# Light feed-forward branch: turns in two pairs with two result tiles between, and one block instead of three

## The chip, the cores and the metric

The kernel runs on one core of a Trainium2 chip. The metric is the time of one execution on the device in microseconds (us), the median of several runs. Its engines are TensorE (PE; its weight loads are PEld), VectorE (DVE), ScalarE (ACT) and GpSimd (POOL); SyncE (SP) issues most of the DMAs.

## What is computed

Four batches of 1024 rows of width 512, in float32:

```
x = x + attention(layernorm(x), ctx) @ Wo           # 8 heads of 64, 2048 context rows a batch
z = layernorm(x)
light  = gelu(rmsnorm(z) @ w1_l.T + b1_l) @ w2_l.T + b2_l          # hidden width 256, every row
scores = coor_descent(z @ routing_token)             # 50 rounds of a soft threshold over each batch
chosen = top 512 rows of each batch by scores
heavy  = gelu(rmsnorm(z[chosen]) @ w1_h.T + b1_h) @ w2_h.T + b2_h  # hidden width 2048
x = x + light, and x[chosen] += heavy
```

Every matrix product is made of three products of parts: an operand is split into a high part, as the matrix engine takes it, and a low part, the rest; high x high, low x high and high x low are summed in PSUM. "Upper half" and "lower half" below are these parts of a tile (names with `hi` and `lo`).

## The kernel before

Four stages run one after the other.

**Attention** (in `attend_and_project`), eight passes of projection and attention over half of the heads of one batch. POOL splits the heavy weights piece by piece meanwhile.

**Output projection** (`project_out`, in the same block). Eight chunks of 512 rows, each of four tiles of 128 rows. A tile is 12 products on PE. DVE adds the tile to x (L267) and, at the end of the chunk, takes the mean and the product with the routing token; ACT squares (L235); DVE works out the scale in six small steps (L283 to L297) and the scores (L299); ACT writes the normalised rows z (L245), which SP stores to `z_rows` (L187). Two x buffers and two z buffers alternate.

**Light branch and routing** (`light_and_route`, a second block). Eight chunks c of 512 rows. PE turns the four column pieces of z(c+1) (`turn`, four 128x128 transposes each, two PSUM banks alternate); ACT writes the upper half scaled by gamma (`turned_hi`, L1307), DVE the lower half (`turned_lo`, L1361). When all four are there PE makes the two hidden tiles (`hidden`, 12 products each). ACT applies gelu and writes its upper half (L1315, L1320), POOL the lower half (L1223). One chunk later PE makes four result tiles (`result`, 7 products each, the first of which adds the bias from a row kept in two parts); DVE adds each to x1 (`add_y`, L1369); SP stores the chunk and loads a piece of the heavy weights into the place that x1 leaves. PE's order is written out by hand:

```
hidden(c, 0)   hidden(c, 1)   turn(c + 1, 0)   turn(c + 1, 1)
result(c - 1, 0)   turn(c + 1, 2)   result(c - 1, 1)   turn(c + 1, 3)
result(c - 1, 2)   result(c - 1, 3)
```

The turn of piece n waits for the lower half of piece n - 2, since they share a bank. Between the DVE steps of a chunk lies the routing, cut into steps by a generator (`routing`): first the scores are turned and their maxima taken, then five groups ("bases") of ten rounds, the last of nine, a group to a chunk. Each group needs an exponential from ACT before it and a logarithm after it; ACT issues that exponential behind the upper half of the next chunk's last piece. After the rounds the chosen scores go to memory and back (L1349, L1231), DVE ranks the tokens of batch 0 in eight steps (`rank_tile`, L1108 to L1113), POOL scatters them to their places (L1134), loads the slots (L1241) and gathers the first 512 rows (L1247).

Before the first hidden tile PE waits for `bias_made` 4: ACT copies the bias row twice (L1329, L1330), behind its first exponential (L1324), and DVE subtracts (L1477).

**Heavy branch** (`heavy`, a third block). For each batch 16 stages: 12 products for a hidden tile and 48 for the result of the stage before, with four turns of the next batch in stages 10 to 13.

A block ends with a wait of all engines for each other. In the trace these waits stand at lines L347 and L1152, the `with` lines of the first and the second block.

Of the kernel before, what the change touches and what calls it, by code (L numbers as in the profile page):

```python
# [25 lines left out]
I32 = mybir.dt.int32  # L26
# [106 lines left out]
Programs = namedtuple("Programs", "sp act dve pe first_load first_split")  # L133
Buffers = namedtuple("Buffers", "light_w x1 x_in z w1_raw w2_raw rt junk xs o_raw raw_0 o_hi o_lo columns ps")
Attention = namedtuple("Attention", "x_lo wo_split scored all_scored maxed all_maxed pt_lo all_turned "
# [3 lines left out]
def project_out(nc, ctx, x, attT, rt, w1, w2, z_rows, scores, bufs, attention, consts):  # L139
# [12 lines left out]
    rt_loaded, w_is_hi, w_is_lo = sem("rt_loaded"), sem("w_is_hi"), sem("w_is_lo")  # L152
    o_loaded = [sem(f"o_loaded{u}") for u in range(2)]
    x_loaded = [sem(f"x_loaded{u}") for u in range(2)]
    o_is_hi, o_is_lo, projected, x1_done = (sem(n) for n in ("o_is_hi", "o_is_lo", "projected", "x1_done"))
    mean_done, along_done, squared, sd_done = (sem(n) for n in ("mean_done", "along_done", "squared", "sd_done"))
    scaling, scaled, z_done = (sem(n) for n in ("scaling", "scaled", "z_done"))
    z_stored = [sem(f"z_stored{u}") for u in range(2)]
# [4 lines left out]
    def on_sp(sp):  # L163
# [85 lines left out]
    def on_dve(dve):  # L249
# [12 lines left out]
        for c in range(LCHUNKS):  # L262
            u = c % 2
            dve.wait_ge(x_loaded[u], (c // 2 + 1) * 16)
            for t in range(TILE):
# [3 lines left out]
                                         accum_out=total[:, t:t + 1]).then_inc(x1_done, 1)  # L269
            dve.wait_ge(x1_done, (c + 1) * TILE)  # L270
# [28 lines left out]
            dve.tensor_tensor(scores[:, c * TILE:(c + 1) * TILE], along[:, :], rstd[:, :], ALU.mult)  # L299

    def on_pe(pe):
# [3 lines left out]
        for c in range(LCHUNKS):  # L305
# [7 lines left out]
            for t in range(TILE):  # L313
                if c >= 2:
# [5 lines left out]
                          for n in range(KT)]).then_inc(projected, 1)  # L320

# [21 lines left out]
def attend_and_project(nc, x, wq, wkv, wo, rt, w1_light, w2_light, ctxT, mask, xnT, w_split, attT, r_row, z_rows,  # L343
                       scores, w1_heavy, w2_heavy, w1_split, w2_split, consts):

    ident, eps = consts["ident"], consts["eps"]
    with ExitStack() as ctx:  # L347
# [5 lines left out]

        with ExitStack() as over_weights:
            o_hi, o_lo = (sb(n, [P, KT, CH], F32R, over_weights) for n in ("c_o_hi", "c_o_lo"))
            o_raw = sb("c_o_raw", [P, KT, CH], F32, over_weights)
# [10 lines left out]
        with ExitStack() as over_heads:  # L367
            light_w = [sb(name, shape, F32R, over_heads) for name, shape in (
                ("light_w1_hi", [P, KT, FL]), ("light_w1_lo", [P, KT, FL]),
                ("light_w2_hi", [P, ML, D]), ("light_w2_lo", [P, ML, D]))]  # L370
            x1 = sb("x1", [P, LCHUNKS, TILE, D], F32, over_heads)
            x_in, z = (sb(n, [P, 2, TILE, D], F32, over_heads) for n in ("c_x_in", "c_z"))
            w1_raw, w2_raw = sb("c_w1", [P, KT, FL], F32, over_heads), sb("c_w2", [P, ML, D], F32, over_heads)
# [3 lines left out]
                "gain", "shift")]  # L377
        ks = sb("b_ks", [P, HALF, M], F32R)
# [18 lines left out]
        raws = (raw_0, raw_1, raw_2)  # L397
        ps = ctx.enter_context(nc.psum_tensor("b_ps", [P, 8, CH], F32))
# [32 lines left out]
        PASSES = B * HALVES  # L431
        following = project_out(
# [4 lines left out]
                      piece_stored, (W_PIECES + HEAVY_PIECES) * 32), consts)  # L437
# [85 lines left out]
        def _(sp):  # L523
# [102 lines left out]
            following.sp(sp)  # L626
            sp.wait_ge(piece_stored, (W_PIECES + HEAVY_PIECES) * 32)

        @block.gpsimd
        def _(pool):  # L630
# [55 lines left out]
            for it in range(B * HALVES):  # L686
# [31 lines left out]
                for s in range(2):  # L718
                    pool.wait_ge(o_stored[s], it * 8 * 16 + 8 * 16)

        @block.scalar
        def _(act):
# [96 lines left out]
            following.act(act)  # L819

        @block.vector
        def _(dve):
# [112 lines left out]
            following.dve(dve)  # L935

# [139 lines left out]
    return light_w, x1  # L1076
# [808 lines left out]
```

## Time and profile before

| | |
|---|---|
| median of 3 runs | 2589.52 us (2589.26 to 2589.92) |
| the profiled execution | 2588.58 us |
| its span, first to last instruction | 2586.8 us |
| mean granted clock of TensorE | 0.984 |
| DVE, ACT, POOL busy | 78%, 68%, 28% |

The span is the time from the first to the last instruction of the profiled execution. An engine's idle time stands in brackets behind the instruction that ended it, with the instruction that released it. The granted clock is 1.0 at 2.4 GHz and 0.5 at 1.2 GHz. The profile names an operation by its output and its inputs; `d_` marks the light block's tiles, `e_` the heavy block's, `c_` the projection's.

### The profile page before, as it was taken

The page shows a single profiled execution, that of the slowest core. Times are in us where ns is not written, and L with a number is a line of the kernel's source. Part 1 is how long each engine was busy: PE and PEld are TensorE (multiplying, and loading weights), DVE is VectorE, ACT ScalarE, POOL GpSimd, SP SyncE. Part 2 cuts the span into 40 slices and gives each one's busy share as a digit, 9 for nine tenths or more (in the row PEclk, how much of TensorE's full clock was granted, in tenths as well). Part 3 has the DMA queues.
Part 4 walks back from the last instruction along what each step waited for, and adds up shares of the span by engine and source line. Part 5 has one row for each costly group of instructions (what it writes and reads, how often), then busy time and mean ns, then how long its engine had stood idle before and what let it go on. Part 6 is the DMA issues. An engine that isn't in the chain of part 4 may idle for free. (4 is left out here: it accounts for less than half of the span.)

```text
span 2586.8 us, 43298 instructions
## 1 busy us (share of the span) xinstructions
PE 2475.1 (96%) x15584; PEld 2198.1 (85%) x15584; DVE 2007.7 (78%) x3842; ACT 1752.5 (68%) x3168; POOL 717.2 (28%) x951
## 2 busy tenths in 40 slices
PE   7999999999999999999999999999999688899998
PEld 7899899889988998898899889988997476688886
DVE  7898899889988987898899789988987585642232
ACT  6888688778877886888688778877886552111110
POOL 1254133303431441243143313422440013330110
PEclk9999999999999999999999999999999799899999
DMA  5123232313232213222132313131129456310110
GB/s 218 45 61 97 97 106 39 104 59 105 46 114 80 49 42 132 93 43 68 67 106 42 115 50 101 46 113 53 45 32 318 166 209 204 111 50 1 49 33 17
DMA packets 119324, 227.97 MB, mean 88 GB/s; under 512 B 33443, under 2 KB 43715, under 8 KB 115013
## 3 DMA queue, kind: packets, MB, share of 16 engines
q1 hardware_dynamic: 98980, 173.73, 22.2%
q0 software_dynamic: 20080, 51.45, 6.5%
q8 instruction: 124, 2.03, 0.4%
q14 instruction: 92, 0.75, 0.1%
q10 hardware_dynamic: 48, 0.02, 0.0%
HBM read 164.14 MB, written 61.00 MB: 87 GB/s over the span
## 5 line engine op out<-in xcount | busy, mean ns | idle before, releaser
L848 DVE TENSOR_TENSOR b_ptlo<-b_ps,b_pthi 128x512 fp32r<-128x512 f32 x1024 | 658.2, 683 | 102.0 <-ACT b_pthi L745 89.8
L745 ACT ACTIVATE b_pthi<-b_ps 128x512 fp32r<-128x512 f32 x1024 | 594.6, 596 | 147.3 <-PE b_ps L1008 114.5
L1008 PE MATMUL b_ps<-ident,b_probs 128*128 128x128 f32 x4096 | 593.6, 273 | 4.0 <-DVE b_ptlo L848 2.1
L1023 PE MATMUL b_ps<-b_pthi,b_vs 128*128 128x256 f32 x2048 | 590.1, 314 | 7.3 <-DVE b_ptlo L848 7.3
L734 ACT ACTIVATE b_probs<-b_probs,b_lowest 128x1024 f32<-128x1024 f32 x512 | 585.4, 1144 | 4.8 <-DVE b_lowest L835 4.6
L1023 PE MATMUL b_ps<-b_ptlo,b_vs 128*128 128x256 f32 x2048 | 526.5, 282 | 0.0
L1008 PEld LDWEIGHTS b_ps<-ident,b_probs 128*128 128x128 f32 x4096 | 475.3, 140 | 42.9 <-issue 6.9
L1023 PEld LDWEIGHTS b_ps<-b_pthi,b_vs 128*128 128x128 f32 x2048 | 388.1, 190 | 15.5 <-DVE b_ptlo L848 10.7
L1023 PEld LDWEIGHTS b_ps<-b_ptlo,b_vs 128*128 128x128 f32 x2048 | 392.1, 191 | 5.3
L835 DVE CUSTOM_DVE_ANT_0 b_probs<-b_ps,b_mask_add,b_lowest 128x1024 f32<-128x1024 f32 x256 | 327.6, 1280 | 30.6 <-DVE b_lowest L835 28.5
L988 PE MATMUL b_ps<-b_ks,b_qhi 128*128 128x512 f32 x1024 | 333.6, 407 | 8.2 <-DVE b_lowest L835 8.2
L988 PE MATMUL b_ps<-b_ks,b_qlo 128*128 128x512 f32 x1024 | 319.3, 393 | 0.0
L702 POOL TENSOR_TENSOR b_o_sum<-b_o_both 64x256 f32<-64x256 f32 x128 | 92.6, 723 | 812.2 <-ACT b_o_both L755 811.7
L835 DVE CUSTOM_DVE_ANT_0 b_probs<-b_ps,b_mask_add 128x1024 f32<-128x1024 f32 x256 | 311.2, 1216 | 0.0
L1665 ACT ACTIVATE e_g<-e_ps,heavy_b 128x512 f32<-128x512 f32 x64 | 44.1, 689 | 307.1 <-PE e_ps L76 307.1
L988 PEld LDWEIGHTS b_ps<-b_ks,b_qlo 128*128 128x128 f32 x1024 | 192.4, 188 | 44.2
L76 PE MATMUL b_ps<-b_xs,b_whi 128*128 128x512 f32 x768 | 204.0, 401 | 22.7 <-DVE b_xs L469 11.1
L1688 DVE CAST e_g_hi<-e_g 128x512 fp32r<-128x512 f32 x64 | 27.8, 435 | 214.7 <-ACT e_g L1665 214.7
L76 PEld LDWEIGHTS b_ps<-b_xs,b_whi 128*128 128x128 f32 x768 | 145.0, 193 | 54.7 <-issue 23.9
L988 PEld LDWEIGHTS b_ps<-b_ks,b_qhi 128*128 128x128 f32 x1024 | 167.1, 191 | 28.0 <-DVE b_lowest L835 15.0
L469 DVE TENSOR_TENSOR b_xs<-b_raw,b_xs 128x512 fp32r<-128x512 f32 x196 | 148.2, 807 | 52.2 <-ACT b_xs L463 51.9
L645 POOL TENSOR_SCALAR b_mask_add<-b_mask_in 128x2048 bf16<-128x2048 uint8 x64 | 123.3, 1927 | 198.4 <-DMA b_mask_in<-mask 161.8
(182 smaller groups left out, 3718.1 us busy)
## 6 DMA issues: line engine op xcount, KB each, us to landing
b_raw<-ctxT SPq DMA_DIRECT2D x32, 1024.0 KB, 6.0
b_mask_in<-mask SPq DMA_DIRECT2D x64, 256.0 KB, 4.3
b_whi<-w_split SPq DMA_DIRECT2D x7, 1536.0 KB, 10.4
b_wlo<-w_split SPq DMA_DIRECT2D x7, 1536.0 KB, 15.2
w_split<-b_piece_hi POOLq DMA_DIRECT2D x76, 128.0 KB, 2.6
w_split<-b_piece POOLq DMA_DIRECT2D x76, 128.0 KB, 3.0
b_raw<-x SPq DMA_DIRECT2D x8, 1024.0 KB, 8.0
xnT<-b_raw SPq DMA_DIRECT2D x8, 1024.0 KB, 4.6
```

What stands on the lines that cost most here:

```text
L76: ins = pe.matmul(out, w, m, start=(n == 0), stop=last and n == len(pairs) - 1, skip_group_check=True)
L469: last = dve.tensor_tensor(xs[:, c % 2, 1, n], raws[RAW_SLOT[c]][:, n, :], f32(xs[:, c % 2, 0, n]), ALU.subtract)
L645: pool.tensor_scalar(mask_add[:, nb % 2 * NT + nt, :], mask_in[:, nt, :], -1.0, BIG, ALU.add, ALU.mult).then_inc(mask_made, 1)
L702: pool.tensor_tensor(o_sum[:, s, :], o_both[:, s, 0, :], o_both[:, s, 1, :], ALU.add).then_inc(o_summed, 1)
L734: act.activation(piece, piece, ACT.Exp, bias=lowest[:, s, 1:2], scale=-1.0, accum_out=sums[:, s, c:c + 1]).then_inc(exped, 1)
L745: act.activation(pthi[:, g % RING, :], ps[:, TB + g % TBANKS, :], ACT.Copy).then_inc(pt_hi, 1)
L835: dve.tensor_tensor_reduce(out=probs[:, s, c * 1024:(c + 1) * 1024], in0=ps[:, SB + 2 * (k % 2):SB + 2 * (k % 2) + 2, :].rearrange("p a n ...
L848: dve.tensor_tensor(ptlo[:, g % RING, :], ps[:, TB + g % TBANKS, :], f32(pthi[:, g % RING, :]), ALU.subtract).then_inc(pt_lo, 1)
L988: last = pe.matmul(ps[:, SB + 2 * (k % 2) + m, :], q[:, h, row:row + P], ks[:, h, col:col + CH], start=q is qhi, stop=q is qlo, skip_group ...
L1008: last = pe.transpose(ps[:, TB + g % TBANKS, m * NB + nt * P:m * NB + (nt + 1) * P], probs[:, j % 2 * NT + nt, col:col + P], ident[:, :])
L1023: last = pe.matmul(ps[:, OB, 0:NB], vs[:, 2 * d + m, j % HALF, :], pt[:, v % RING, m * NB:(m + 1) * NB], start=(d == 0 and m == 0 and pt i ...
L1665: act.activation(g[:, v % 2, :], ps[:, MB + v % 2, :], ACT.Gelu, bias=b1_col[:, m:m + 1]).then_inc(g_done, 1)
```

## The change

Three things change together.

1. **One block.** All five engine programs of the light and of the heavy branch are called behind each other in the one block of the attention. Where a block's end stood, single waits name what a buffer or a value needs: `z_stored`, `x1_done`, `scores_made`, `out_stored`, `w1_arrived`, `w2_arrived` and others. All buffers are laid out again; b2 gets a buffer of its own, `b2_in`, where it was loaded into the ranking's `row`. The heavy branch uses the same PSUM banks for turns and hidden tiles as the light one.
2. **An early start.** The load of z chunks 0 and 1 and of the small columns is issued while the projection runs, in SP's queue between the store of z chunk 5 and that of chunk 6. The four turns of chunk 0 lie behind tiles 1 and 2 of the projection's last chunk on PE and on DVE, and ahead of the last chunk's normalisation on ACT.
3. **The order.** In the light branch turns 0 and 1 of the next chunk are followed by result tiles 0 and 1, then by turns 2 and 3 and result tiles 2 and 3. DVE's additions follow that order.

```diff
@@ project_out
             if c + 4 < LCHUNKS:
                 load_o(c + 4)
+            if c == LCHUNKS - 2:
+                light.sp(sp)
             store_z(c)
-        for u in range(2):
-            sp.wait_ge(z_stored[u], 16 * LCHUNKS // 2)
...
                 split_hi(c + 2)
+            if c == LCHUNKS - 1:
+                light.act(act)
             act.wait_ge(mean_done, c + 1)
...
                                          accum_out=total[:, t:t + 1]).then_inc(x1_done, 1)
+                if c == LCHUNKS - 1:
+                    light.dve(dve, t)
...
                           for n in range(KT)]).then_inc(projected, 1)
+                if c == LCHUNKS - 1:
+                    light.pe(pe, t)
@@ attend_and_project (the same on each engine)
             following.pe(pe)
-    return light_w, x1
+            light.pe(pe)
+            heavy.pe(pe)
@@ light_and_route
+    def load_z(sp, c):
+        if c >= 2:
+
+            sp.wait_ge(turned, (c - 1) * KT)
+        else:
+
+            sp.wait_ge(projection.o_is_lo, LCHUNKS - 2 + c)
+        sp.wait_ge(projection.z_stored[c % 2], 16 * (c // 2 + 1))
+        sp.dma_start(z[:, c % 2], rows_of(z_rows, c)).then_inc(z_loaded[c % 2], 16)
...
+    def start_sp(sp):
+        load_z(sp, 0)
+        sp.wait_ge(projection.w_is_lo, 2)
+        sp.dma_start(gamma_col[:, :], gamma).then_inc(small_loaded, 16)
+        sp.dma_start(b1_col[:, :], b1).then_inc(small_loaded, 16)
+        load_z(sp, 1)
+        for at in (0, 32):
+            sp.dma_start(b2_in[at:at + 1, :], b2.rearrange("(a d) -> a d", a=1)).then_inc(b2_loaded, 16)
...
+    def start_act(act):
+
+        act.wait_ge(small_loaded, 32)
+        act.wait_ge(projection.projected, (LCHUNKS - 1) * TILE)
+        for n in range(KT):
+            turned_hi(act, 0, n)
...
+    def start_dve(dve, t):
+
+        for n in {1: (0, 1), 2: (2, 3)}.get(t, ()):
+            if n == 0:
+                dve.wait_ge(small_loaded, 32)
+                dve.wait_ge(projection.projected, (LCHUNKS - 1) * TILE)
+            turned_lo(dve, 0, n)
...
+    def start_pe(pe, t):
+
+        for n in {1: (0, 1), 2: (2, 3)}.get(t, ()):
+            turn(pe, 0, n)
...
+        pool.wait_ge(projection.z_stored[1], 16 * LCHUNKS // 2)
+        for c in range(BASES + 2):
+            hidden_lo(c, 0)
...
+            elif m == 0:
+
+                act.wait_ge(projection.along_done, LCHUNKS * TILE)
+            act.activation(g[:, m, :], ps[:, MB + m, :], ACT.Gelu, bias=b1_col[:, m:m + 1]).then_inc(g_done, 1)
...
+            dve.wait_ge(projection.scores_made, LCHUNKS)
...
+            add_y(c - 1, 1)
             if c < LCHUNKS:
-                turned_lo(c + 1, 2)
-            add_y(c - 1, 1)
-            if c < LCHUNKS:
-                turned_lo(c + 1, 3)
+                turned_lo(dve, c + 1, 2)
+                turned_lo(dve, c + 1, 3)
...
+        pe.wait_ge(pick_made, 3)
+        pe.wait_ge(bias_made, 4)
+        for c in range(LCHUNKS):
+            hidden(c, 0)
+            hidden(c, 1)
+            turn(pe, c + 1, 0)
+            turn(pe, c + 1, 1)
+            result(c - 1, 0)
+            result(c - 1, 1)
+            turn(pe, c + 1, 2)
+            turn(pe, c + 1, 3)
+            result(c - 1, 2)
+            result(c - 1, 3)
@@ heavy
-        YB, MB, TB = 0, 4, 6
+    TB, MB, YB = 0, 2, 4
...
+        pool.wait_ge(light.out_stored, 16 * LCHUNKS)
+        pool.wait_ge(light.turned, LCHUNKS * KT)
+        load_rest(0)
...
+                else:
+                    pe.wait_ge(light.z_first, ST * 16)
...
+            elif v == 0:
+                pe.wait_ge(light.g_done, LCHUNKS * ML)
+                pe.wait_ge(light.w1_arrived, 16 * 2 * KT)
...
+            if v == 0:
+                pe.wait_ge(light.w2_arrived, 16 * (LCHUNKS - 1))
+                pe.wait_ge(light.out_done, LCHUNKS * TILE)
             if v == MH - 2:
 
-                    pe.wait_ge(w2_arrived, 16 * MH // 2)
+                pe.wait_ge(light.w2_last, 16)
```

## Rows read from the trace of the kernel before

**Rows 1.** Part 1 of the page: busy us (share of the span) xinstructions of each engine.
```profile
PE 2475.1 (96%) x15584; PEld 2198.1 (85%) x15584; DVE 2007.7 (78%) x3842; ACT 1752.5 (68%) x3168; POOL 717.2 (28%) x951
```

**Rows 2.** Stage windows: us, busy (x instructions) by engine, granted clock, DMA share, GB/s.
```profile
2030.50:2049.50 19.00, 0.13 (x2) 0.03 (x1) 6.77 (x29) 7.84 (x16) 2.20 (x10) 0.56 0.43 155
...
2215.00:2586.00 371.00, 360.10 (x1580) 293.32 (x1579) 142.69 (x323) 51.08 (x76) 62.83 (x64) 0.99 0.10 31
```

**Rows 3.** Timeline of PE, join to light: start, us, instruction [idle before <-releaser].
```profile
2019.57 11.04 PE L76 MATMUL b_ps<-b_xs 128*128 128x512 f32 x48
...
2049.47 1.97 PE L1499 MATMUL d_ps<-ident,z 128*128 128x128 f32 x8 [18.87 <-DMA z<-z_rows]
...
2056.28 2.04 PE L76 MATMUL d_ps<-z_light_hi,light_w_hi 128*128 128x512 f32 x4 [1.66 <-DVE z_light_lo L1361]
```

**Rows 4.** Timeline of ACT at the same join.
```profile
2025.32 2.93 ACT L245 ACTIVATE c_z<-x,c_shift,c_gain 128x512 f32<-128x512 f32 x4 [1.25 <-DVE c_shift L297]
...
2036.19 2.93 ACT L245 ACTIVATE c_z<-x,c_shift,c_gain 128x512 f32<-128x512 f32 x4 [1.25 <-DVE c_shift L297]
...
2046.25 0.31 ACT L1324 ACTIVATE d_e<-d_above 32x128 f32<-32x128 f32 x1 [1.07 <-DVE d_above L1390]
...
2049.75 0.63 ACT L1329 ACTIVATE d_bias_row<-row 1x512 fp32r<-1x512 f32 x1 [3.19 <-DMA row<-b_l]
```

**Rows 5.** Timeline of DVE at the same join.
```profile
2043.95 0.84 DVE L1374 STREAM_TRANSPOSE d_flat<-scores 32x32 f32<-32x32 f32 x4 [7.72 <-PEq L347]
...
2051.13 0.68 DVE L1477 TENSOR_TENSOR d_bias_row<-row,d_bias_row 1x512 fp32r<-1x512 f32 x1 [4.91 <-ACT d_bias_row L1330]
```

**Rows 6.** DMA issues, 2010 to 2260: count, KB each, median us to landing.
```profile
z<-z_rows SPq DMA_DIRECT2D x8, 1024.0 KB, 5.6
...
slots<-pay,place POOLq DMA_INDIRECT x17, 3.5
```

**Rows 7.** Windows, columns as in rows 2: four chunks; DVE's rounds of one chunk.
```profile
2056.30:2069.10 12.80, 9.67 (x40) 7.48 (x40) 10.62 (x56) 6.46 (x10) 1.29 (x1) 0.85 0.47 168
...
2086.30:2104.30 18.00, 15.55 (x69) 12.52 (x68) 14.03 (x62) 9.67 (x14) 2.63 (x2) 0.91 0.50 172
...
2122.20:2137.70 15.50, 13.88 (x69) 11.28 (x68) 13.24 (x54) 9.13 (x14) 2.61 (x2) 1.00 0.76 273
...
2152.70:2172.50 19.80, 15.49 (x69) 12.50 (x68) 17.26 (x51) 5.18 (x8) 2.57 (x3) 0.91 0.30 108
...
2085.60:2096.10 10.50, 9.56 (x53) 1.00 0.69 236
```

**Rows 8.** Timeline of PE, light branch: three turns that it waited for.
```profile
2096.88 0.66 PE L1499 MATMUL d_ps<-ident,z 128*128 128x128 f32 x4 [2.45 <-DVE z_light_lo L1361]
...
2131.92 0.66 PE L1499 MATMUL d_ps<-ident,z 128*128 128x128 f32 x4 [1.62 <-DVE z_light_lo L1361]
...
2165.11 0.66 PE L1499 MATMUL d_ps<-ident,z 128*128 128x128 f32 x4 [4.31 <-DVE z_light_lo L1361]
```

**Rows 9.** Timeline of ACT, light branch: a table load and the exponential.
```profile
2101.93 1.28 ACT L1324 ACT_TABLE_LOAD   x1
2103.23 0.31 ACT L1324 ACTIVATE d_e<-d_above 32x128 f32<-32x128 f32 x1
```

**Rows 10.** Timeline of DVE, light branch: a lower half; the first rank.
```profile
2101.95 0.75 DVE L1361 SCALAR_TENSOR_TENSOR z_light_lo<-d_ps,d_gamma,z_light_hi 128x512 fp32r<-128x512 f32 x1 [0.87 <-ACT z_light_hi L1307]
...
2151.00 1.27 DVE L1111 TENSOR_SCALAR_CACHE_REDUCE junk<-row,sel 128x1024 bf16<-128x1024 f32 x1
```

**Rows 11.** POOL at the join to heavy: the eight scatters together; timeline after them.
```profile
L1134 POOL DMA_INDIRECT slots<-pay,place x8: 963/967/1071, 2174.4 to 2183.4; - x8
...
2192.30 0.83 POOL L1241 DMA_DIRECT2D slot<-slots  x1 [5.40 <-DMA slots<-pay,place]
...
2199.26 0.95 POOL L1247 DMA_INDIRECT z<-z_rows,slot  x1 [0.30 <-issue]
```

**Rows 12.** Timeline of PE, join to the heavy branch.
```profile
2206.70 1.94 PE L1751 MATMUL e_ps<-ident,z 128*128 128x128 f32 x8 [12.94 <-PEq L1152]
```

More of the change, by code:

```diff
@@ L819, in _ @@
             following.act(act)
+            light.act(act)
+            heavy.act(act)
         @block.vector
@@ L935, in _ @@
             following.dve(dve)
+            light.dve(dve)
+            heavy.dve(dve)
         @block.tensor
@@ new lines, in light_and_route @@
+    z_hi, z_lo = rest.z_light
+    g, g_hi, g_lo, small = rest.light
+    (flat, above, e, least, pick, bias_row, b2_in, gamma_col, b1_col, chosen, same, apart, spread, own, top1, top,
+     part, level, lg, base, one_minus) = (small[n] for n in (
+        "flat", "above", "e", "least", "pick", "bias_row", "b2_in", "gamma", "b1", "chosen", "same", "apart",
+        "spread", "own", "top1", "top", "part", "level", "lg", "base", "one_minus"))
+    sem = lambda name: ctx.enter_context(nc.semaphore("d_" + name))
@@ new lines, in start_dve, with turn @@
+    def start_dve(dve, t):
[4 more added lines that the diff above has]
+            turned_lo(dve, 0, n)
+    def turn(pe, c, n):
+        if c == LCHUNKS:
+            return
+        if n == 0:
+            pe.wait_ge(z_loaded[c % 2], 16 * (c // 2 + 1))
+        if c * KT + n >= 2:
+            pe.wait_ge(z_is_lo, c * KT + n - 1)
+        else:
+            pe.wait_ge(projection.x1_done, (LCHUNKS - 2) * TILE + n + 1)
+        for t in range(TILE):
+            last = pe.transpose(ps[:, TB + n % 2, t * P:(t + 1) * P], z[:, c % 2, t, n * P:(n + 1) * P],
+                                ident[:, :])
+        last.then_inc(turned, 1)
@@ new lines, in on_pool @@
+        load_rest(0)
+        for b in range(1, B):
+            pool.wait_ge(placed, b)
+            scatter_tokens(pool, ranks, slots, b, scattered[b])
+            if b == 1:
+                load_z(1)
+        for b in range(B):
+            if b:
+                load_rest(b)
+            if 1 <= b < B - 1:
+                load_z(b + 1)
+            for t in range(ST):
+                pool.wait_ge(y_done, b * ST + t + 1)
+                pool.indirect_dma_start(out=out_rows, out_offset=by_token(slot, b * ST + t),
+                                        in_=z[:, 1, t, :], in_offset=None).then_inc(y_stored[t], 16)
@@ new lines, in on_pool, with on_act, turned_hi @@
+        for t in range(ST):
+            pool.wait_ge(y_stored[t], B * 16)
+    def on_act(act):
+        def turned_hi(b, n):
+            act.wait_ge(turned, b * KT + n + 1)
+            act.activation(z_hi[:, b % 2, n, :], ps[:, TB + n % 2, :], ACT.Copy,
+                           scale=gamma_col[:, n:n + 1]).then_inc(z_is_hi, 1)
+        act.wait_ge(light.heavy_loaded, 32)
+        for n in range(KT):
+            turned_hi(0, n)
+        for v in range(STAGES):
+            b, m = v // MH, v % MH
+            act.wait_ge(mid_done, v + 1)
+            if v >= 2:
+                act.wait_ge(g_is_lo, v - 1)
+            act.activation(g[:, v % 2, :], ps[:, MB + v % 2, :], ACT.Gelu,
+                           bias=b1_col[:, m:m + 1]).then_inc(g_done, 1)
+            if b + 1 < B and m in TURN_AT:
+                turned_hi(b + 1, TURN_AT.index(m))
```

1163 lines of the change are left out of this document (560 added, 603 removed).

## The prediction

> **What bounds the kernel now.** I read the page first: PE is busy for 96% of the span [rows 1], so time can only come from stretches in which PE waits. The stage windows show where these are. The heavy branch at the end keeps PE busy for 360 of 371 us; at the join of the projection block to the light block PE has 0.13 us of work in 19 [rows 2]. Between them lies the light branch, whose windows, one for each chunk, are 12.8 to 19.8 us long [rows 7]. The timeline of PE gives the borders. The last projection run starts at 2019.57 and lasts 11.04; the next PE work is a transpose at 2049.47, after 18.87 us idle, released by the load of z; the first light product starts at 2056.28 [rows 3]. The first heavy transpose comes at 2206.70, 12.94 us idle, released by the block's end [rows 12]; from there to 2586.8 it is 380.1 us. The change alters the heavy branch's PSUM banks and waits, not its work, so that is a constant here. The timelines of DVE, ACT and POOL show what paces the light branch and its two joins.
>
> **The opening.** Now the block's end waits for the store of the last z chunk; then z is loaded, b2 is loaded, the bias row is split and z is turned. After the change z chunk 0 is loaded while chunk 7 is projected, its four turns lie between projection tiles, and b2 has a buffer of its own, loaded early. What is left ahead of the first light product is the wait for the bias row (bias_made 4). In program order that stands behind ScalarE's last normalisation and the routing's first step.
>
> First the delay that the inserted work causes. SP would issue the load of z chunk 0 at about 2019.3, right behind the store of chunk 5. Such a load lands after a median of 5.6 us [rows 6]; the store in front of it shares the queues: I take 2026. A projection tile, 12 products, is 2.72 us (11.04 over four tiles, less an overlap) [rows 3], so PE has finished tiles 0 and 1 by 2025.0. Turns 0 and 1 then end near 2027, tile 2 near 2029.6. ACT is free at 2028.3 [rows 4]; its halves of about 0.7 and DVE's of about 0.7 [rows 10] release turns 2 and 3 at 2029.7 and 2030.4; tile 3 runs from 2030.9 to 2033.6, in place of 2030.5. The last chunk's normalisation is late by 3.2 us: DVE's scores, ended at 2036.2 (2043.95 less the 7.72 idle [rows 5]), become 2039.4; ACT's last four, 2036.19 to 2039.12, become 2039.4 to 2042.3 [rows 4].
>
> From there: DVE's start of the routing takes 2.3 us, from 2043.95 to ACT's exponential at 2046.25 [rows 4, 5], and lies beside ACT's work. ACT goes on with a table load of 1.28, the exponential of 0.31 and two bias copies of 0.63 [rows 4, 9]: 2042.3 + 2.9 = 2045.2. DVE's subtraction of 0.68 [rows 5] ends it at 2045.9. First light product at 2045.9, not 2056.28: **10.4 us earlier**. PE has waited 12 us and starts at the lower clock (1.2 GHz), as it does now: the first four products took 2.04 us [rows 3], and the granted clock over the first chunk was 0.85 [rows 7]. That loss stays and cancels. If z lands 2 us later, tile 3 and all behind it move by some 1.5.
>
> Here a rule of the Trainium skill has another price. "ScalarE: Activation LUTs", section "What ACT_TABLE_LOAD costs", counts a drain of about 1380 ns to each switch of table, 2.66 us in all. The trace has a load of 1.28 us at 2101.93 and the exponential behind it at 2103.23 [rows 9]: no drain is seen. By the page the opening would gain about 9 us instead of 10.4; I go by the row.
>
> **The light branch, chunk by chunk.** PE's own work for a chunk is two hidden tiles of 12 products (5.45), four turns of 0.4 and four result tiles of 7 products (1.6 each), 13.5 us; a chunk of the middle takes 18.0 [rows 7]. The difference: turn 2 of the next chunk waits for DVE's lower half of turn 0, which stands behind ten rounds of the routing. PE waited 2.45 us there, 1.62 in the chunk with nine rounds, 4.31 in the one with the ranks [rows 8]. The chunks with 2.45 and 4.31 had the clock at 0.91, the one with 1.62 had it at 1.00 [rows 7]. DVE is not a bound of its own: it waits 0.87 for the last turn [rows 10] and then to about 2103.5 for ACT's exponential, which stands behind the same turn [rows 9]. PE and DVE wait in a ring.
>
> Two result tiles between the pairs of turns give DVE 1.6 us more before PE needs it, and the last two turns follow each other, so ACT's exponential and DVE's next rounds start earlier. A full chunk of DVE's is then 10.5 (rounds with two additions, the instructions slowed beside POOL included [rows 7]), two halves 1.4, two additions 1.3, the step between bases 0.4 and two halves 1.4: 15.0 us. PE, with 13.5 to 13.8 and about 1 us of wait, is level with it. I followed the queues from 2045.9 on, from hidden tile to hidden tile. Seven periods, now and then: 12.8 and 13.0 (the first chunk has no result tiles), 17.2 and 15.9, 18.0 and 14.9, 17.9 and 14.95, 15.5 and 14.0, 15.0 and 14.9, 19.8 and 18.5. The sixth gains nothing: POOL stands in wait for the store of the scores, so result tile 0 waits for its lower half, as now. In the seventh DVE ranks tokens from 2151.00 [rows 10] until just before PE's 2165.11 [rows 8]; the extra tile takes 1.4 off the 4.31, and the clock falls all the same. Together 116.2 becomes 106.3: **9.9 us**. Bounds: 5, if three of the chunks still lose their clock (0.91 over 18 us [rows 7] is 3.2 us at half rate, 1.6 lost each); 12, if the seventh keeps its clock too and PE's 1 us of wait goes.
>
> The last chunk: the tokens are placed some 21 us earlier than now (20.3 for the hidden tiles and 1 for turn 3, which no longer stands behind a result tile). POOL makes eight scatters before the last two lower halves, so PE's wait there shrinks by about 1: **1 us**.
>
> **The join to the heavy branch.** What ends last is POOL's chain: eight scatters, the last started at 2183.4; the slot load at 2192.30, held 5.40 by their landing; the fourth gather at 2199.26 [rows 11]; its landing, some 6 us, and 1.3 for the block's end make PE's 2206.70 [rows 12]. The chain stays as long as it is, as the same stores and loads of 1 MB run beside it. Only the block's end goes: **1.3 us**. The weights don't become the new wait: their last store moves with the chunks, w2's last load is asked for only at stage 14, and the seventh would be there by about 2182, before the first heavy result at 2198. The row and slot loads that SP and POOL issue behind this are as early against the heavy tiles as now.
>
> **Sum.** 10.4 + 9.9 + 1.0 + 1.3 = 22.6 us. By the chain: last gather 2177.9, landed 2184.0, 380.1 more is 2564.1 of span. The profiled execution took 2588.58 with a span of 2586.8; the median of the runs is 2589.52, 0.9 above it. So 2589.5 - 22.6 = **2567**.
>
> **Rivals.**
> 1. The order gives nothing: DVE is the true bound of the light branch and only the joins pay, 2589.5 - 10.4 - 1.3 = 2577.8. For it: DVE was busy 9.56 of the 10.5 us of a chunk's rounds [rows 7]. Against: its idle time ahead of the next rounds, all of it behind PE and ACT [rows 9, 10].
> 2. The opening gives less: z chunk 0 lands late behind the store, and the starts of light work, which stand ahead of the last normalisation in ACT's and DVE's queues, hold it up. Each us is lost whole, as the bias row hangs on it. With a delay of 8 in place of 3.2 the time is 2571.7.
> 3. The last chain shrinks: the last scatter is 8.9 us from its start to the slot load [rows 11], where such a scatter lands after a median of 3.5 [rows 6]. Were the 1 MB transfers out of its way, 5.4 us more would go: 2561.6.
> 4. The other side: all buffers are laid out anew. If that made PE's 15584 products [rows 1], which set the pace of the attention and the heavy branch, 1.45 ns longer each, the 22.6 us were gone; from 1.8 ns on the kernel is slower by over 0.2%; at 2 ns it takes 2598. No row speaks for it, and no instruction of those parts is changed.
> 5. The change removes no wait, because the waits put in place of the block's ends ask for the same last events: 2588 to 2590. Against it: the long event, the store of z chunk 7, then holds only POOL's first lower half, wanted near 2051 and free by 2047.
>
> **Chances.** Forecast 0.68 (its own range 2562 to 2572, from the bounds of the order and the z load), rival 1 0.08, rival 2 0.11, rival 3 0.07, rival 4 0.02, rival 5 0.04. A measurement of this kernel can tell 0.2%, 5.2 us, from no change. Faster: forecast and rivals 1 to 3, 0.94; same: rival 5, 0.04; slower: rival 4, 0.02. Range 2560 to 2576.
>
> **What would show it.** PE idle between the last projection tile and the first light product near 12 us, ended by the bias row, and turns of chunk 0 between tiles 1, 2 and 3. Middle chunks with periods near 15 us, waits for the lower half near 1 us and the clock at 1.00; the sixth about 15, the seventh over 18. First heavy transpose near 2184, released by the gather, and 380 us from there to the end. It is wrong if the first light product comes after 2048, if DVE's rounds start later against the hidden tiles than now, or if another wait than the gather opens the heavy branch.

## The result, and the profile after

The changed kernel takes 2567.4 us (median of 4 runs, 2564.85 to 2571.3); the kernel before took 2589.72 beside it (2589.26 to 2590.92). The ratio is 0.9913, with a 95% interval of 0.9898 to 0.9929: 22 us faster. The prediction was 2567.0. The total is right; two of its terms were larger than what this pair of profiles shows, and a gain that it did not have filled the gap.

The profiled execution took 2566.34 us with a span of 2564.6. Part 1 of its page, against [rows 1]:

```profile
PE 2466.4 (96%) x15584; PEld 2194.9 (86%) x15584; DVE 2007.3 (78%) x3842; ACT 1752.4 (68%) x3168; POOL 719.0 (28%) x951
```

The same count of products keeps PE busy 8.7 us less. Part of that is the order's: from the first light product to the first scatter PE's busy time falls from 101.6 to 97.8 us, since fewer products run at the low clock. The larger part is the first sign of an unexpected term: in the heavy branch it falls from 366.1 to 360.0 us.

I cut both spans at five events and compare the stretches:

| stretch | before | after | gain | predicted |
|---|---|---|---|---|
| start of the span to the last four projection tiles | 2019.57 | 2019.03 | 0.5 | 0 |
| from there to the first light product | 36.71 | 29.75 | 7.0 | 10.4 |
| to the first scatter | 118.10 | 107.11 | 11.0 | 10.9 |
| to the first heavy transpose | 32.32 | 33.00 | -0.7 | 1.3 |
| heavy branch to the end of the span | 380.1 | 375.7 | 4.4 | 0 |
| sum | 2586.8 | 2564.6 | 22.2 | 22.6 |

PE's work in the first stretch is the same in every kernel of this study, and its length wandered from 2017.8 to 2024.6 us over the profiles. So medians of different kernels carry some us of drift, and stretches are compared inside their own execution. Each stretch above is read from one profile on either side; the experiments below show how far such a stretch moves by itself.

**The opening.** Timeline of PE in the changed kernel (start, us, instruction, idle before and its releaser), against [rows 3]:

```profile
2019.03 5.60 PE L76 MATMUL b_ps<-b_xs 128*128 128x512 f32 x24
2027.56 1.13 PE L1295 MATMUL d_ps<-ident,z 128*128 128x128 f32 x8 [2.92 <-DMA z<-z_rows]
2028.40 4.58 PE L76 MATMUL b_ps<-b_xs 128*128 128x512 f32 x12
2032.83 1.03 PE L1295 MATMUL d_ps<-ident,z 128*128 128x128 f32 x8
2033.62 2.98 PE L76 MATMUL b_ps<-b_xs 128*128 128x512 f32 x12
2048.78 2.05 PE L76 MATMUL d_ps<-z_light_hi,light_w_hi 128*128 128x512 f32 x4 [12.19 <-issue]
```

The store and the load that SP issued ahead of it:

```profile
2018.37 0.36 SPq L192 DMA_DIRECT2D z_rows<-c_z  x1
2018.82 0.45 SPq L1240 DMA_DIRECT2D z<-z_rows  x1
```

ACT at the end of the last normalisation, against [rows 4]:

```profile
2042.18 2.92 ACT L252 ACTIVATE c_z<-x,c_shift,c_gain 128x512 f32<-128x512 f32 x4 [1.25 <-DVE c_shift L306]
2045.12 1.28 ACT L1423 ACT_TABLE_LOAD   x1
2046.42 0.31 ACT L1423 ACTIVATE d_e<-d_above 32x128 f32<-32x128 f32 x1
```

Windows of the wait and of the tile behind it (columns as in [rows 2]):

```profile
2021.00:2028.40 7.40, 4.48 (x25) 3.51 (x24) 4.26 (x17) 5.50 (x13) 0.00 (x0) 1.00 1.03 336
2028.40:2033.00 4.60, 4.60 (x17) 3.64 (x16) 1.41 (x2) 1.19 (x2) 0.00 (x0) 0.63 0.68 244
```

The load of z chunk 0 was issued at 2018.82, right behind the store of 1 MB, and landed about 2027.5, 8.7 us later; the DMA engines were busy all the time in between (share 1.03). PE stood 2.92 us, and the next tile ran at a granted clock of 0.63 and took 4.58 us in place of 2.7. All behind it, the last normalisation and the bias row, moved with it.

**The light branch.** Windows of four chunks, against [rows 7]:

```profile
2048.80:2061.60 12.80, 9.57 (x41) 7.41 (x41) 11.31 (x56) 6.64 (x10) 1.29 (x1) 0.86 0.73 263
...
2077.40:2092.30 14.90, 14.00 (x69) 11.32 (x68) 13.72 (x61) 9.59 (x14) 2.62 (x2) 1.00 0.60 209
...
2121.40:2136.30 14.90, 13.81 (x69) 11.42 (x68) 7.26 (x15) 7.41 (x11) 3.93 (x4) 1.00 0.91 354
2136.30:2155.80 19.50, 16.51 (x69) 13.56 (x68) 18.90 (x56) 5.17 (x8) 3.04 (x3) 0.82 0.30 109
```

Three waits of PE, against [rows 8]:

```profile
2087.96 1.31 PE L1295 MATMUL d_ps<-ident,z 128*128 128x128 f32 x8 [0.90 <-DVE z_light_lo L1271]
...
2148.97 1.97 PE L1295 MATMUL d_ps<-ident,z 128*128 128x128 f32 x8 [2.99 <-DVE z_light_lo L1271]
...
2168.51 0.50 PE L76 MATMUL d_ps<-d_bias_row,d_pick 128*128 128x512 f32 x1 [0.69 <-POOL d_g_lo L1337]
```

The seven periods are 12.8, 15.8, 14.9, 15.0, 14.1, 14.9 and 19.5 us, 107.1 in all (116.2 before, 106.3 predicted). The third and the fourth wait 0.9 us and, like the next two, keep the clock at 1.00. The first two stood at 0.86 and 0.89 (waits of 1.66 and 1.56 us close together); after them only the seventh, the one with the ranks, loses it: 0.82.

**The join to the heavy branch.** POOL's first and last scatter, slot load and last gather, against [rows 11]:

```profile
2155.89 1.07 POOL L1166 DMA_INDIRECT slots<-pay,place  x1 [1.63 <-DVE place L1160]
...
2164.92 0.97 POOL L1166 DMA_INDIRECT slots<-pay,place  x1 [0.31 <-issue]
...
2175.95 0.83 POOL L1357 DMA_DIRECT2D slot<-slots  x1 [7.50 <-DMA slots<-pay,place]
...
2183.00 0.95 POOL L1363 DMA_INDIRECT z<-z_rows,slot  x1 [0.30 <-issue]
```

PE's first heavy transposes, against [rows 12]:

```profile
2188.89 1.97 PE L1827 MATMUL e_ps<-ident,z 128*128 128x128 f32 x8 [13.74 <-DMA z<-z_rows,slot]
```

The block's end is gone (the last gather to PE's transpose is 5.9 us, it was 7.4), but the slot load comes 11.0 us behind the last scatter's start, where it came 8.9 behind it before. The one pays for the other in this pair of profiles; experiments 1, 3 and 5 show below how much of that is chance.

**The heavy branch.** Timeline of PE in the middle of the branch, kernel before, a hidden tile and part of the result products behind it:

```profile
2313.66 1.08 PE L76 MATMUL e_ps<-z_heavy_hi,w_hi 128*128 128x512 f32 x4
...
2316.85 0.64 PE L1778 MATMUL e_ps<-w_both,e_g_hi 128*128 128x512 f32 x2
2317.33 0.39 PE L1778 MATMUL e_ps<-w_both,e_g_lo 128*128 128x512 f32 x1
...
2319.20 1.08 PE L76 MATMUL e_ps<-z_heavy_hi,w_hi 128*128 128x512 f32 x4
```

The same of the changed kernel:

```profile
2316.05 1.07 PE L76 MATMUL e_ps<-z_heavy_hi,w_hi 128*128 128x512 f32 x4
...
2319.23 0.61 PE L1860 MATMUL e_ps<-w_both,e_g_hi 128*128 128x512 f32 x2
2319.68 0.39 PE L1860 MATMUL e_ps<-w_both,e_g_lo 128*128 128x512 f32 x1
...
2321.49 1.07 PE L76 MATMUL e_ps<-z_heavy_hi,w_hi 128*128 128x512 f32 x4
```

A stage has 24 products, 12 for the hidden tile and 12 for the result (the 48 given for the result in the description of the kernel is wrong: four tiles of three products). It takes 5.54 us before and 5.44 after, without any wait and at full clock in both. The hidden tile takes 2.7 us in both; the difference lies in the result products: from the start of two successive products with g_hi to the next with g_lo it is 0.48 us in one and 0.45 in the other. Over 64 stages that is about 6 us; 1.5 are given back at the very end (the last scatter to the end of the span: 8.8 and 10.35).

### The profile page after: what moved, and what is told of

Its sections match the earlier page's. It is cut to its first block, busy times and chain, and to the rows that moved or that the text cites. A ratio compares the mean times of both kernels' runs of the same rounds, so it can differ in the third digit from the quotient of the medians.

```text
span 2564.6 us, 43294 instructions
## 1 busy us (share of the span) xinstructions
PE 2466.4 (96%) x15584; PEld 2194.9 (86%) x15584; DVE 2007.3 (78%) x3842; ACT 1752.4 (68%) x3168; POOL 719.0 (28%) x951
## 4 chain that ended last, share of the span: by engine, by line
PE 85%; DVE 7%; DMA 3%; issue 2%; ACT 2%; POOL 1%; SPq 0%; DVEq 0%; ACTq 0%; POOLq 0%
PE b_ps L1019 18%; PE b_ps L76 17%; PE b_ps L1054 17%; PE b_ps L1039 17%; PE e_ps L76 7%; PE e_ps L1860 7%; DVE b_xs L492 1%; DVE b_probs L864 1%; DVE b_ptlo L877 1%; DMA b_raw<-x 1%; PE d_ps L76 1%; PE b_ps L1004 1%; DMA slots<-pay,place 0%; ACT b_pthi L772 0%; DVE d_least L1485 0%
## 5 line engine op out<-in xcount | busy, mean ns | idle before, releaser
L1054 PEld LDWEIGHTS b_ps<-b_pthi,b_vs 128*128 128x128 f32 x2048 | 387.5, 189 | 15.1 <-DVE b_ptlo L877 10.1
```

The source lines that it names most:

```text
L1054: last = pe.matmul(ps[:, OB, 0:NB], vs[:, 2 * d + m, j % HALF, :], pt[:, v % RING, m * NB:(m + 1) * NB], start=(d == 0 and m == 0 and pt i ...
```

## Experiments

The open questions: is the order worth what the table says, what made the opening smaller, is the scatters' landing really longer and what stretches it, and where do the 4.4 us come from? "Opening" below is the time from the last four projection tiles to the first light product, "join" that from the last scatter's start to the slot load, "heavy" that from the first heavy transpose to the end of the span.

**1. The order alone,** put into the kernel before:

```diff
                 result(c - 1, 0)
-                turn(c + 1, 2)
                 result(c - 1, 1)
+                turn(c + 1, 2)
                 turn(c + 1, 3)
```

> The kernel before with the new order alone (two pairs of turns, two result tiles between, DVE's additions to match); three blocks, old layout, old start. Theory A (the order opens the ring of PE and DVE by itself): the seven periods of the light branch shrink from 116.2 us to about 107, as in the changed kernel, and the last chunk by 1 or less: about 2580 us. Rival B (the order needs the other parts, or DVE is the bound): periods near 116, 2588 to 2590 us. The heavy branch stays at 380 us in both.

Measured: 2582.37 us, ratio 0.9956 (0.9939 to 0.9972). The opening is 37.0 and heavy 379.9, as before. The first seven periods are 12.6, 15.4, 15.0, 15.0, 14.2, 14.6 and 18.1, 104.8 us; the way from the first light product to the first heavy transpose is 140.05 us, against 150.4 before and 140.1 in the changed kernel. Waits of PE in it:

```profile
2100.11 1.31 PE L1498 MATMUL d_ps<-ident,z 128*128 128x128 f32 x8 [0.82 <-DVE z_light_lo L1361]
...
2160.83 1.97 PE L1498 MATMUL d_ps<-ident,z 128*128 128x128 f32 x8 [2.80 <-DVE z_light_lo L1361]
```

Theory A holds, and rival 1 of the prediction is out: the order by itself is worth 10.4 us up to the first heavy transpose (150.4 - 140.05) and 11.9 up to the first scatter (118.1 to 106.2). The difference is the join: here it took 10.15 us, where it took 8.9 in the kernel before, though its code is the same. The ratio is worth 11 us, with an interval of 7 to 16.

**2. The old order in the changed kernel** (the same edit the other way round).

> The changed kernel with the old order of turns and result tiles; one block, early start and new layout stay. Theory A: the periods of the middle chunks go back to 17 to 18 us with a wait of about 2.4 us for the lower half, and the time to about 2567.4 + 9 to 10 = 2577 us. Rival B (the order is worth nothing): 2567 to 2569 us. In both the heavy branch stays at 375.7 us, since nothing of it is touched.

Measured: 2578.12 us, ratio 0.9938 (0.9922 to 0.9955). First light product to first heavy transpose 148.8 us, 8.65 more than in the changed kernel; periods 12.9, 17.0, 17.9, 15.5, 15.5, 14.7 and 20.0. The fourth chunk escaped: its wait was 1.66 us and it kept the clock, where before the wait was 2.46. So the ring is not equally costly in each execution. The heavy branch stayed short, 376.6 us, so the order has nothing to do with that.

**3. The PSUM banks alone,** in the kernel before:

```diff
-        YB, MB, TB = 0, 4, 6
+        YB, MB, TB = 4, 2, 0
```

> The kernel before with one change: the heavy branch keeps its PSUM banks as the changed kernel has them (turns 0 and 1, hidden tiles 2 and 3, results 4 to 7, in place of 6 and 7, 4 and 5, 0 to 3). The changed kernel's heavy branch took 375.7 us from its first transpose to the end, against 380.1. Theory C (the banks are the cause): the branch takes about 376 us here, a stage 5.44 in place of 5.54 us, and the kernel 2585.3. Rival D (the places of the tiles in SBUF, or the single block, are the cause): 380 us and 2589.7.

Measured: 2591.74 us, ratio 0.9997 (0.9987 to 1.0006); heavy 379.6, stage 5.54. The banks are not the cause.

Nothing ahead of the heavy branch differs from the kernel before, so this profile also shows what varies by itself. PE's wait in the third chunk:

```profile
2102.27 0.66 PE L1499 MATMUL d_ps<-ident,z 128*128 128x128 f32 x4 [2.46 <-DVE z_light_lo L1361]
```

The window of that chunk (columns as in [rows 2]):

```profile
2091.70:2108.10 16.40, 13.95 (x70) 11.28 (x69) 14.03 (x60) 9.61 (x14) 2.62 (x2) 1.00 0.57 189
```

The join, POOL's last scatter and slot load:

```profile
2186.07 0.97 POOL L1134 DMA_INDIRECT slots<-pay,place  x1 [0.30 <-issue]
...
2196.62 0.83 POOL L1241 DMA_DIRECT2D slot<-slots  x1 [7.06 <-DMA slots<-pay,place]
```

The wait is the 2.45 us of the kernel before [rows 8], and so is the one of the fourth chunk (2.47), but both chunks kept the clock at 1.00 and took 16.4 us, not 18. So the same wait left the clock down in one profile and up in another. The join took 10.55 us, not 8.9; in experiment 5, again with the old join, 11.7.

**4. z loaded a chunk earlier,** in the changed kernel:

```diff
-            if c == LCHUNKS - 2:
+            if c == LCHUNKS - 3:
                 light.sp(sp)
```

> The changed kernel with the load of z chunks 0 and 1 and of the small columns issued one chunk of the projection earlier, ahead of the store of z chunk 5 (about 2010 in place of 2018.8). Theory E (the late landing of z chunk 0, 2027.5, is what made the opening pay 7 us in place of 10.4): PE waits no more between tiles 1 and 2 (2.92 now), tile 2 runs at 2.7 in place of 4.6, the last normalisation and the first light product come 3 to 5 us earlier: 2563 to 2564.5. Rival F (PE's early turns free the last tiles sooner but DVE or ACT hold the chain): under 1 us, 2567.

Measured: 2565.56 us, ratio 0.9891 (0.9875 to 0.9908). Timeline of PE:

```profile
2020.98 5.61 PE L76 MATMUL b_ps<-b_xs 128*128 128x512 f32 x24
2026.42 1.03 PE L1295 MATMUL d_ps<-ident,z 128*128 128x128 f32 x8
2027.21 2.98 PE L76 MATMUL b_ps<-b_xs 128*128 128x512 f32 x12
2031.32 1.31 PE L1295 MATMUL d_ps<-ident,z 128*128 128x128 f32 x8 [1.13 <-DVE z_light_lo L1271]
...
2047.59 2.04 PE L76 MATMUL d_ps<-z_light_hi,light_w_hi 128*128 128x512 f32 x4 [12.18 <-issue]
```

The wait and the slow tile are gone, the opening is 26.6 us, 3.1 less than in the changed kernel and 10.1 less than before: within 0.3 us of what the prediction had. Theory E holds for the opening, though the time missed its range of 2563 to 2564.5; the median alone would not show the gain (1.8 us under the changed kernel's, with the drift in both). The edit both issues the load earlier and puts it ahead of the store, and doesn't part the two.

**5 and 6. The two g tiles of the heavy branch moved by 32 bytes,** in SBUF, the on-chip memory that PE reads its operands from, in the kernel before (from multiples of 64 bytes to 32 past one) and in the changed kernel (the other way):

```diff
+    sb("pad", [P, 8])
     g_hi, g_lo = sb("g_hi", [P, GR, CH], F32R), sb("g_lo", [P, GR, CH], F32R)
```

> The kernel before with 32 bytes of padding ahead of the heavy branch's two g tiles (parts of gelu's output, PE's weights in the result products). In the kernel before these tiles begin at addresses that are multiples of 64 bytes and w2 at 32 past one; in the changed kernel all three are at 32 past one. In the traces only the result products differ: two that follow each other with g_hi as weights take 0.63 to 0.64 us before and 0.61 after, and hidden tiles take the same. Theory G (the address of the g tiles is the cause): stage 5.44 us in place of 5.54, heavy branch about 376 us, kernel 4 us under before. Rival D2 (something else of the new layout or of the single block): 380 us, no change.

Measured in the kernel before: 2593.92 us, ratio 1.0006 (0.9996 to 1.0015); heavy 381.3. No gain: here theory G failed and the rival D2 was right. The slow products have only changed places: the pair with g_hi now takes 0.62 us, but others start 0.24 us apart in place of 0.23, and a stage is 5.55.

> The changed kernel with 32 bytes of padding ahead of the same two tiles, so that they begin at multiples of 64 bytes again. Theory G: heavy branch back from 375.7 to about 380 us, kernel about 2571.5. Rival D2: 375.7 us and 2567.4.

Measured in the changed kernel: 2572.35 us, ratio 0.9926 (0.9909 to 0.9943); heavy 381.4, 5.7 more than without the pad. In the changed layout 32 bytes cost the whole gain. What the pad moves is more than g_hi and g_lo, so two more runs part them.

**9 and 10. Gelu's output e_g moved without the two tiles that PE reads, and those two without e_g's place against a multiple of 64** (one pad behind g_lo; one pad ahead of g_hi and one behind g_lo), one run each. What lies behind e_g moves with it, by 32 bytes in the first and by 64 in the second:

> The changed kernel with 32 bytes of padding between the two g tiles that PE reads and gelu's own output e_g, which ACT writes and DVE reads: PE's operands stay where they were (32 past a multiple of 64), e_g and all behind it go to multiples of 64, as in the kernel before. Theory K (the place of e_g decides: PE's products are held up by ACT's and DVE's accesses): heavy branch 380 us, stage 5.53 to 5.55. Theory G (the place of PE's g tiles decides): 376 us, stage 5.44.

> The counterpart: the two g tiles that PE reads begin at multiples of 64, e_g stays at 32 past one. Theory G: heavy branch 380 us. Theory K: 376 us. If both this and the run beside it are slow, it is the difference of the two addresses that DVE's operations join, or both; if both are fast, neither tile alone decides.

Measured: 2568.65 us and heavy 376.1; 2573.26 us and heavy 381.8. Two hidden tiles of PE's timeline with e_g moved, one stage apart:

```profile
2318.36 1.07 PE L76 MATMUL e_ps<-z_heavy_hi,w_hi 128*128 128x512 f32 x4
...
2323.80 1.07 PE L76 MATMUL e_ps<-z_heavy_hi,w_hi 128*128 128x512 f32 x4
```

Two first result products with PE's tiles moved, one stage apart:

```profile
2316.73 0.39 PE L1862 MATMUL e_ps<-w_both,e_g_hi 128*128 128x512 f32 x1
...
2322.26 0.39 PE L1862 MATMUL e_ps<-w_both,e_g_hi 128*128 128x512 f32 x1
```

A stage is 5.44 us in one and 5.53 in the other. Single runs are enough here, since the heavy branch hardly varies by itself: it took 375.4 to 376.6 us in the six profiles with the short stage (the changed kernel and experiments 2, 4, 7, 8 and 9; 11 and 12, below, have waits of their own there), and 379.6 to 381.8 in the six with the long one (the kernel before and experiments 1, 3, 5, 6 and 10). Theory G holds for the changed layout: the place in SBUF of the two tiles that PE loads as weights decides, and e_g, which ACT and DVE use, has no part in it. It is not the whole rule, since the same step gave nothing in the old layout.

**7. The identity moved to the alignment of the other operands,** with the earlier z load: 32 bytes of pad ahead of it and 32 behind.

> The kernel with the earlier z load, with 32 bytes of padding ahead of the identity and 32 behind it: the identity, which all transposes use, begins at 32 past a multiple of 64 like every other operand of PE; the rest moves by 64 bytes. If it is two operands of unlike address, one after the other, that cost PE time, the product behind each group of transposes in the attention (0.36 us against 0.28 for the others) gets shorter, and some 1000 such groups give up to tens of us. Rival: these 0.08 us belong to the change from transposes to products, or the rule holds for g alone: within 1 us of 2565.6.

Measured: 2562.99 us, ratio 0.9888 (0.9872 to 0.9905). The groups of the attention are unchanged (a transpose 273 ns, a product with b_pthi 313, as in experiment 4); only the products of b_ks with b_qhi fell from 407 to 405 ns. Heavy 376.1, join 11.2. No tens of us: the unlike alignment of the identity and the products' operands costs nothing that this run shows. Against experiment 4 the intervals overlap, so 2.6 us are not shown.

**8. Three 1 MB loads held back until the slot load has landed,** with the earlier z load:

```diff
+        sp.wait_ge(out_stored, 16 * (LCHUNKS - 2))
+        store_out(LCHUNKS - 2)
+        sp.wait_ge(slot_loaded, 16)
         load_w1(KT)
...
```

> The kernel with the earlier z load, with three of the 1 MB loads of heavy weights (w1_lo's first piece, w2's pieces 5 and 6) held back on SP until the slot load has landed; the store of chunk 6 goes ahead of them. Theory H (the scatters land late, 10 us behind the last start, because these transfers share the queues; undisturbed they take 3.5): the slot load comes 5 us earlier, about 2169.5 after a first scatter at 2155.5, the first heavy transpose too, and the kernel takes 2560 to 2562. Rival I (the held loads then crowd the gathers, or the heavy tiles wait for w1_lo): what is won on the scatters is lost behind, 2564 to 2567. Rival J (the scatters' landing is their own): no change.

Measured: 2563.42 us, ratio 0.9889 (0.9872 to 0.9905). POOL's last scatter, slot load and last gather:

```profile
2165.65 0.97 POOL L1166 DMA_INDIRECT slots<-pay,place  x1 [0.30 <-issue]
2169.90 0.83 POOL L1357 DMA_DIRECT2D slot<-slots  x1 [0.75 <-DMA slots<-pay,place]
...
2178.23 0.96 POOL L1363 DMA_INDIRECT z<-z_rows,slot  x1 [0.30 <-issue]
```

PE's first heavy transposes:

```profile
2187.76 1.97 PE L1830 MATMUL e_ps<-ident,z 128*128 128x128 f32 x8 [10.28 <-DMA z<-z_rows,slot]
```

The join fell from 10.3 to 4.25 us. But the slot load landed later, and the gathers 9.5 us behind the last one's start in place of 5.8: theory H was right on the cause and rival I on the gain (1.2 us from first light product to first heavy transpose); the time lies between their two ranges.

**11. Held until the gathers have landed,** w1_lo's piece not held:

```diff
         load_w1(KT)
+        sp.wait_ge(z_first, 16 * ST)
         for c in range(LCHUNKS - 2, LCHUNKS):
```

> The kernel with the earlier z load; w1_lo's first piece is loaded when the tokens are placed, as before, but the loads of w2's pieces 5 to 7 and the stores of chunks 6 and 7 wait on SP until the four gathers have landed. In the run with loads held until the slot load, the slot load was issued 4.25 us behind the last scatter's start in place of 10.3, but the gathers then landed 9.5 us behind the last one's start in place of 5.8. Theory H2 (both delays are the shared queues): slot load 4 to 5 us behind the last scatter, gathers 3.6 to 4 us behind the last, the first heavy transpose 7 to 8 us earlier against the first light product (132 in place of 140.0), the first heavy result not held up by more than 2 us: 2557 to 2559. Rival L (w2's pieces 5 and 6 then come too late for the first heavy result): the heavy branch starts early but stalls by 5 us or more at its first result: 2562 to 2566.

Measured: 2569.07 us, ratio 0.9914 (0.99 to 0.9927), above both ranges. The first heavy transpose came 131.8 us behind the first light product, as H2 said; then the heavy branch took 388.4 us. Neither theory had the reason. DVE's wait:

```profile
2206.22 1.28 DVE L1143 TENSOR_SCALAR_CACHE_REDUCE e_junk<-e_rows,sel 128x1024 bf16<-128x1024 f32 x1 [12.67 <-DMA e_rows<-score_row]
```

PE's wait behind it:

```profile
2210.63 0.80 PE L1861 MATMUL e_ps<-w_both,e_g_hi 128*128 128x512 f32 x1 [9.23 <-DVE e_g_lo L1763]
```

The score rows stand on SP's queue behind the held stores; DVE ranks with them between two lower halves of g, and PE needs the second.

**12. The same with the rows ahead:** the row loads and b2 go ahead of w2's piece 6, the store of chunk 7 and piece 7.

> As the run that held transfers until the gathers had landed, but the loads of the score rows and of the heavy b2 go ahead of the load of w2's piece 6, the store of chunk 7 and the load of piece 7. In that run the heavy branch began 8.2 us earlier against the first light product (131.8 us in place of 140.0) and then took 388.4 us in place of 376: DVE stood 12.67 us in wait for the rows in its ranking, and PE behind it 9.23 us for a lower half of g. Theory M (the late rows are all that was lost): 131.8 us stay, no wait of PE over 2 us in the first heavy stages, heavy branch 376 to 378 us, kernel 2557 to 2559. Rival N (the same bytes now delay w2's pieces or the remaining gathers): a wait of 5 us or more moves to another place, 2562 or more.

Measured: 2559.8 us (2557.41 to 2561.66), ratio 0.988 (0.9863 to 0.9896), the lowest of all; its interval still overlaps that of experiment 4, and the range expected was 2557 to 2559. POOL's slot load and last gather:

```profile
2165.38 0.83 POOL L1358 DMA_DIRECT2D slot<-slots  x1 [0.73 <-DMA slots<-pay,place]
...
2172.41 0.95 POOL L1364 DMA_INDIRECT z<-z_rows,slot  x1 [0.30 <-issue]
```

PE's first heavy transposes:

```profile
2176.10 1.97 PE L1835 MATMUL e_ps<-ident,z 128*128 128x128 f32 x8 [3.12 <-DMA z<-z_rows,slot]
```

The last scatter started at 2161.16, so the join is 4.2 us, the gathers land 3.7 behind the last, and the heavy branch starts 131.8 us behind the first light product: 8.2 us earlier than in experiment 4. Heavy is 379.6, not 376 to 378: PE waits 2.06 us at the first heavy result, where it doesn't wait in experiment 4. Theory M holds but for that remnant.

## Why the prediction was right in its sum and wrong in three terms

The sum matched by luck: against the prediction the terms missed by -3.4, +0.1, -2.0 and +4.4 us, the first stretch added 0.5 of drift, and together that is -0.4. Of the signs that the prediction named, the middle chunks, the sixth, the seventh and the gather came as said. One sign of being wrong came true, the first light product after 2048 (2048.78), the first heavy transpose was at 2188.9, not near 2184, and from there it was 375.7 us, not 380.

**The order: right.** 9.9 and 1.0 us were predicted (the seven periods listed there add up to 106.15, not 106.3); 11.0 came, 9.2 of it in the seven periods, and 11.9 with the order alone. The steps hold one by one: waits of about 1 us in the middle chunks, the clock at 1.00 there, the sixth period 14.9, the seventh still over 18 with its clock lost. The seventh was 19.5 in the changed kernel and 18.1 to 18.4 in experiments 1, 4 and 12 (granted clock 0.82 against 0.91), so the 18.5 was right for the others. One step is weaker than it looked: the prediction tied the loss of the clock to a wait of 2.45 us, and experiment 3 has that wait twice with the clock at 1.00. So the old order was dearer in the profile before (116.2 us for the seven periods) than it was in experiment 3 (114.7). What else decides on the clock stays open.

**The opening: the z load was mis-sized.** The prediction had z landing at 2026, by a median of 5.6 us and an allowance for the store ahead; it took 8.7. "If z lands 2 us later, tile 3 and all behind it move by some 1.5" was wrong twice: the wait is whole, and behind a wait of 2.92 us the next tile ran at 0.63 of the clock and cost 1.9 us more. Tile 3 began 14.6 us after the last run began, not 11.3: the 3.3 us that the term lost. This is rival 2 at part of its price. Experiment 4 supports the rest of the working: 10.1 us with z there in time.

ACT's table load at 2045.12 is followed by the exponential 1.30 us later. So the drain that the Trainium skill adds ("ScalarE: Activation LUTs", "What ACT_TABLE_LOAD costs") is not seen here either, and the 9 us, the estimate by that page for the opening, stand against the 10.1 measured in experiment 4.

**The join: the failed step is "The chain stays as long as it is, as the same stores and loads of 1 MB run beside it".** They do run beside it, but the chain's length is no constant. From the last scatter to the slot load it took 8.9 us in the profile before and 11.0 in the changed kernel. With the old join it also took 10.15, 10.55 and 11.7 us (experiments 1, 3 and 5), and with the new one 9.7 to 11.5 (experiments 2, 4, 6, 7, 9 and 10). So no run shows that the change lengthened it; the prediction took over the lowest of the values. From the first scatter to the first heavy transpose the four profiles with the old join have a mean of 33.8 us and the seven with the new one 32.6: 1.2 less, close to the 1.3 predicted, and the block's end went, at 1.5 us in this pair. Rival 3 had the mechanism, that the transfers are in the way; it was wrong only in that the change does not move them out. Experiments 8, 11 and 12 show it: 10.3 us become 4.2 when they wait. By the Trainium skill ("Trainium Kernel Development and Optimization", "Key Constraints") DMAs of SP, ACT and POOL share the same 16 engines and interleave; the scatters are POOL's, the 1 MB transfers SP's, and the traces agree: with the earlier z load the eight scatters' median to landing was 7.0 us beside them (experiment 4) and 4.2, 6.0 and 6.4 with most of them held (8, 11 and 12), and that of the four gathers 6.6 beside them and 3.5 in 11 and 12.

**The heavy branch: the failed step is "The change alters the heavy branch's PSUM banks and waits, not its work, so that is a constant here".** The work is the same, but its pace is not: the branch became 4.4 us shorter, and this, with 0.5 us of drift, hid the 5.4 us missing above. Rival 4 had the mechanism, a new layout that alters the pace of PE's products, but only with the sign of a loss, at 2 in 100 and with "no row speaks for it". That was true of the rows; the lesson is that the layout was an unknown of either sign. Experiments 6, 9 and 10 show that the place of the heavy g tiles is enough to make the gain come and go. Why an address matters, and why the same shift of 32 bytes gave nothing in the old layout, stays open.

## What to carry to other kernels

When two queues' work is spliced together early, issue the transfer a whole chunk ahead: here the wait for a late load cost its 2.9 us and then 1.9 more in a tile at the low clock. The chain of small indirect transfers on the path was stretched by the large ones beside it, so try to hold the large ones, and then look at what else stands behind them on that queue. Before a wait on DMAs is entered in a sum as a constant, read it in more than one profile. After any change of layout compare the time of a stage without waits, before and after, since a total that agrees with a prediction can be the sum of two misses.

## What the runs showed of the hardware

- The start-to-start time of PE's products depended on where the weights' tiles lie in SBUF: 5.44 us for a stage of 24 products of 512 columns in one place, 5.53 to 5.55 in others, at a granted clock of 1.00 with no wait. The form of the rule stays open.
- The length of a wait of PE did not decide by itself whether the clock fell. After 2.92 us a tile stood at 0.63. Waits of 0.9 us left chunks at 1.00. Waits of 2.45 and 2.46 us left 0.91 and 0.90 in the kernel before and 1.00 in experiment 3, a wait of 2.99 us 0.82 in the changed kernel and one of 2.98 us 0.91 in experiment 4. The figures between are means of stretches at full and at half clock.
- Eight scatters from POOL took 8.9 to 11.7 us from the last start to the next step beside 1 MB transfers, in eleven profiles, and 4.2 in the three without most of them.
